# Another order of the steps of all engines, the router bias in a transfer by itself, and 0/1 columns over 128 rows

## The diff under test

All entries of PLACES get other slots, and with them the steps of every engine another order; FILL_ORDER and one slot of TAKE0_AT change too. The router bias, in a semaphore by itself, is fetched ahead of the first weights, and ScalarE no longer waits for both bias transfers before its first step. The 0/1 columns `picks` and the weights' rows `w_rows` grow from 64 rows to 128, the rows added being zeros.

```diff
     "ffn0 0 0": (
-        ("route", 0, 0, 0, 0, 0, 7, 7, 1, 1, 1, 7, 0),
-        ("cut", 0, "dve", 0, 0, 0),
-        ("cut", 1, "dve", 0, 0, 4),
...
+        ("route", 0, 0, 0, 0, 0, 2, 1, 1, 1, 1, 3, 1),
+        ("cut", 0, "dve", 0, 0, 2),
+        ("cut", 1, "dve", 0, 0, 0),
...
     "ffn0 2 0": (
-        ("ln", 2, 1, 7, 0, 8, 11, 11, 12),
-        ("route", 2, 1, 13, 15, 15, 31, 26, 24, 27, 30, 40, 53),
-        ("cut", 13, "dve", 10, 10, 8),
-        ("cut", 15, "pool", 9, 0, 7),
-        ("load", 13, "sp", 1),
-        ("load", 12, "sp", 4),
-        ("end0", 1, 1, 2, 3, 5, 5, 6, 6),
-        ("load", 15, "sp", 4),
-        ("cut", 14, "pool", 10, 3, 8),
-        ("cut", 16, "pool", 12, 3, 18),
-        ("cut", 19, "pool", 12, 16, 25),
+        ("ln", 2, 1, 4, 0, 8, 10, 11, 10),
+        ("load", 13, "sp", 7),
+        ("cut", 16, "pool", 10, 8, 26),
+        ("cut", 13, "dve", 6, 6, 9),
+        ("route", 2, 1, 15, 15, 15, 41, 47, 35, 37, 44, 46, 68),
+        ("end0", 1, 1, 0, 0, 3, 2, 4, 3),
+        ("cut", 15, "pool", 4, 2, 12),
+        ("cut", 17, "pool", 10, 13, 24),
+        ("cut", 18, "dve", 14, 14, 25),
+        ("load", 12, "sp", 2),
+        ("load", 15, "sp", 0),
         ("load", 14, "sp", 3),
-        ("cut", 17, "pool", 12, 18, 24),
-        ("spread", 2, 0, 6, 15),
-        ("cut", 12, "dve", 8, 8, 6),
-        ("cut", 18, "dve", 14, 13, 19),
+        ("spread", 2, 0, 14, 14),
+        ("cut", 19, "pool", 14, 17, 29),
+        ("cut", 14, "pool", 5, 4, 12),
+        ("cut", 12, "dve", 4, 4, 7),
     ),
...
-FILL_ORDER = "qqqqkqkqkkqqkqkqqkqqkqqkqkkqkqqkqkkqkqkqkqkkkkkk"
+FILL_ORDER = "qqqqqkkqkkqqqqkkqqkqkqkqqkkqkqqkqkqkkqkqkqkkkkkk"
...
-TAKE0_AT = (25, 39, 57)
+TAKE0_AT = (25, 39, 56)
...
-        w_rows = sb("w_rows", [2 * E0, HALF], F32R)
-        twice = sb("twice", [2 * E0, E0], F32)
-        picks = sb("picks", [2 * E0, E0, I0], F32R)
+        w_rows = sb("w_rows", [P, HALF], F32R)
+        twice = sb("twice", [P, E0], F32)
+        picks = sb("picks", [P, E0, I0], F32R)
...
             if vt.gf == 0:
-                eng.wait_ge(bias_in, 32)
+                eng.wait_ge(br_in, 16)
...
         def pe_pick(eng, vt, k):
+            if pick_use(vt, k) == 0:
+                eng.wait_ge(rows_zeroed, 2)
...
-                eng.activation(w_rows[:, :], bank7[0:2 * E0, 0:HALF], ACT.Copy).then_inc(pick_hi_ready, 1)
+                eng.activation(w_rows[0:2 * E0, :], bank7[0:2 * E0, 0:HALF], ACT.Copy).then_inc(pick_hi_ready, 1)
...
-                    if vt.v:
-                        eng.wait_ge(hid_ready, vt.v * NU0)
+                    eng.wait_ge(*((hid_ready, vt.v * NU0) if vt.v else (bias_in, 16)))
...
+                eng.wait_ge(rows_zeroed, 1)
...
-            eng.tensor_copy(picks[:, experts, :], twice[:, experts].unsqueeze(2).broadcast_to([2 * E0, E0 // 4, I0])).then_inc(picks_ready, 1)
+            eng.tensor_copy(picks[:, experts, :], twice[:, experts].unsqueeze(2).broadcast_to([P, E0 // 4, I0])).then_inc(picks_ready, 1)
...
             eng.dma_start(wr[:, :], w0[:, WR * P:WR * P + E0]).then_inc(wr_in, 16)
+            eng.dma_start(br[:, :, :], router_bias).then_inc(br_in, 16)
             sp_early(eng, 0)
             eng.dma_start(bias[:, :], biases).then_inc(bias_in, 16)
-            eng.dma_start(br[:, :, :], router_bias).then_inc(bias_in, 16)
             sp_early(eng, 1)
...
-            eng.wait_ge(bias_in, 32)
             run(eng, "act")
...
+            eng.memset(twice[2 * E0:P, :], 0.0).then_inc(rows_zeroed, 1)
+            eng.memset(w_rows[2 * E0:P, :].bitcast(F32), 0.0).then_inc(rows_zeroed, 1)
             run(eng, "dve")
```

More of the change, by code:

```diff
@@ L238 @@
     "start": (
-        ("ln", 0, 0, 14, 7, 14, 21, 16, 15),
+        ("ln", 0, 0, 22, 27, 28, 38, 35, 32),
     ),
     "ffn0 0 0": (
-        ("route", 0, 0, 0, 0, 0, 7, 7, 1, 1, 1, 7, 0),
-        ("cut", 7, "pool", 5, 26, 13),
-        ("cut", 0, "dve", 0, 0, 0),
-        ("cut", 1, "dve", 0, 0, 4),
[L246 to L251, removed]
@@ L252 @@
-        ("spread", 0, 0, 20, 6),
-        ("ln", 0, 1, 0, 0, 0, 3, 2, 2),
-        ("cut", 6, "pool", 10, 18, 15),
+        ("cut", 5, "dve", 5, 9, 16),
+        ("cut", 7, "pool", 10, 27, 6),
+        ("route", 0, 0, 0, 0, 0, 2, 1, 1, 1, 1, 3, 1),
+        ("cut", 0, "dve", 0, 0, 2),
+        ("cut", 1, "dve", 0, 0, 0),
+        ("cut", 3, "dve", 1, 4, 8),
+        ("route", 0, 1, 4, 6, 6, 10, 7, 15, 18, 11, 12, 26),
+        ("cut", 8, "pool", 8, 7, 23),
+        ("cut", 2, "pool", 2, 2, 10),
@@ L255 @@
+        ("ln", 0, 1, 0, 1, 0, 3, 2, 2),
+        ("cut", 6, "pool", 8, 20, 26),
+        ("spread", 0, 0, 14, 1),
+        ("cut", 4, "pool", 1, 4, 3),
     ),
     "ffn0 0 1": (
[L257 to L262, removed]
@@ L263 @@
-        ("spread", 0, 1, 16, 16),
+        ("ln", 1, 0, 1, 10, 5, 7, 8, 7),
+        ("tail0", 0, 0, 0, 0, 0, 0, 0, 0),
+        ("spread", 0, 1, 17, 25),
+        ("qkv", 1, 0, 25, 9, 9, 10, 12, 12, 12, 16, 13, 13, 14, 14, 14, 14, 16, 16, 16, 17, 22, 32, 53, 46, 49),
+        ("cut", 9, "pool", 7, 10, 1),
+        ("cut", 10, "pool", 8, 32, 19),
+        ("cut", 11, "dve", 4, 7, 6),
     ),
     "ffn0 2 0": (
-        ("ln", 2, 1, 7, 0, 8, 11, 11, 12),
-        ("route", 2, 1, 13, 15, 15, 31, 26, 24, 27, 30, 40, 53),
@@ L295 @@
-        ("ln", 3, 0, 2, 3, 5, 7, 8, 7),
-        ("spread", 2, 1, 5, 8),
+        ("cut", 21, "pool", 0, 0, 11),
+        ("cut", 20, "pool", 0, 0, 1),
+        ("cut", 26, "pool", 6, 2, 8),
+        ("cut", 28, "pool", 16, 36, 20),
+        ("route", 3, 0, 10, 11, 11, 13, 14, 28, 18, 13, 36, 38),
+        ("cut", 23, "pool", 0, 0, 9),
+        ("tail0", 2, 0, 0, 1, 1, 0, 1, 0),
+        ("cut", 24, "pool", 9, 1, 6),
+        ("cut", 22, "pool", 0, 0, 0),
+        ("ln", 3, 0, 2, 0, 3, 7, 7, 8),
@@ L297 @@
+        ("spread", 2, 1, 4, 4),
+        ("cut", 27, "dve", 14, 16, 25),
+        ("cut", 25, "pool", 23, 23, 42),
     ),
     "ffn1 3 0": (
[L299 to L304, removed]
+        ("route", 3, 1, 25, 26, 27, 28, 31, 56, 45, 43, 42, 66),
+        ("cut", 31, "pool", 5, 22, 25),
@@ L305 @@
+        ("tail0", 2, 1, 1, 4, 4, 3, 5, 6),
+        ("ln", 3, 1, 6, 10, 10, 13, 14, 17),
+        ("cut", 29, "pool", 14, 19, 38),
+        ("cut", 30, "pool", 6, 35, 8),
     ),
     "ffn1 3 1": (
[3 rows of a table removed]
[3 rows of a table added]
     ),
     "ffn1 5 0": (
-        ("route", 5, 1, 23, 23, 24, 26, 28, 36, 41, 26, 13, 45),
-        ("end1", 4, 1, 1, 3, 1, 4, 5, 3, 6, 10),
-        ("ln", 5, 1, 15, 18, 16, 20, 19, 20),
+        ("ln", 5, 1, 15, 22, 19, 22, 21, 21),
+        ("end1", 4, 1, 3, 4, 5, 5, 6, 5, 8, 12),
+        ("route", 5, 1, 24, 23, 24, 27, 30, 42, 32, 20, 8, 45),
@@ L315 @@
     ),
     "ffn1 5 1": (
-        ("tail1", 5, 0, 3, 4, 4, 4, 4, 5, 3, 1, 8, 4, 11, 13),
-        ("store", 5, 0, 22),
+        ("tail1", 5, 0, 2, 2, 2, 3, 3, 6, 0, 4, 5, 11, 9, 11),
+        ("store", 5, 0, 29),
     ),
     "attn0": (
[L321 to L326, removed]
@@ L327 @@
-        ("bias", 1, 1, 11),
-        ("qkv", 1, 1, 5, 6, 5, 6, 6, 5, 6, 7, 9, 6, 7, 9, 9, 10, 9, 9, 10, 13, 13, 13, 13, 16, 18),
+        ("tail0", 0, 1, 0, 1, 2, 4, 2, 2),
+        ("bias", 1, 1, 15),
+        ("ln", 2, 0, 51, 49, 54, 65, 65, 54),
+        ("route", 2, 0, 66, 66, 54, 69, 83, 79, 74, 86, 59, 70),
+        ("bias", 1, 0, 5),
+        ("end0", 1, 0, 39, 44, 46, 43, 53, 45),
+        ("ln", 1, 1, 2, 4, 3, 5, 4, 4),
+        ("qkv", 1, 1, 3, 6, 6, 7, 7, 7, 7, 7, 10, 9, 8, 9, 9, 10, 9, 9, 10, 11, 13, 15, 14, 17, 19),
@@ L329 @@
     ),
     "attn1": (
[3 rows of a table removed]
[L334 to L338, removed]
[3 rows of a table added]
+        ("bias", 4, 1, 37),
+        ("bias", 4, 0, 0),
+        ("route", 5, 0, 41, 45, 44, 56, 46, 60, 58, 38, 38, 45),
+        ("ln", 5, 0, 28, 23, 31, 40, 31, 36),
+        ("qkv1", 4, 1, 5, 6, 5, 6, 7, 5, 7, 8, 9, 8, 8, 9, 8, 7, 10),
     ),
@@ L340 @@
     "end": (
-        ("store", 5, 1, 0),
-        ("tail1", 5, 1, 10, 10, 10, 14, 19, 19, 25, 25, 27, 31, 33, 27),
+        ("store", 5, 1, 5),
+        ("tail1", 5, 1, 4, 7, 7, 8, 8, 8, 3, 7, 12, 16, 27, 23),
     ),
 }
-FILL_ORDER = "qqqqkqkqkkqqkqkqqkqqkqqkqkkqkqqkqkkqkqkqkqkkkkkk"
+FILL_ORDER = "qqqqqkkqkkqqqqkkqqkqkqkqqkkqkqqkqkqkkqkqkqkkkkkk"
 NEGATE_AT = (2, 5, 10, 13, 19, 25, 33, 42)
@@ L519, in build @@
         own = slice(I0, 2 * I0)
-        wr_in, wr_hi_ready, wr_lo_ready, heads_out, x_in_sem, consts_in, bias_in, row_in = map(sem, ("wr_in", "wr_hi_ready", "wr_lo_ready", "heads_out", "x_in_sem", "consts_in", "bias_in", "row_in"))
+        wr_in, br_in, wr_hi_ready, wr_lo_ready, heads_out, x_in_sem, consts_in, bias_in, row_in = map(sem, ("wr_in", "br_in", "wr_hi_ready", "wr_lo_ready", "heads_out", "x_in_sem", "consts_in", "bias_in", "row_in"))
         down_in = [sem(f"w0_down_in{g}") for g in range(-(-NU0 // LOAD))]
@@ L527, in build @@
```

(2 more changed lines are left out.)

## The program it belongs to

```python
x = x + 0.5 * ffn0(layernorm(x))   # 32 experts of width 64, weights of the top 8, and a shared expert
x = x + attn0(layernorm(x))        # 16 heads of 8, causal softmax
x = x + 0.5 * ffn0(layernorm(x))
x = x + 0.5 * ffn1(layernorm(x))   # 8 experts of width 512, softmax over masked scores
x = x + attn1(layernorm(x))        # 16 heads of 8, relu kernel, a layernorm inside
x = x + 0.5 * ffn1(layernorm(x))

# ffn0, for T tokens x
aff = sigmoid(x @ Wr + br);  top_v, top_i = top_k(aff, 8)
w_full[t, top_i] = top_v / (sum(top_v) + 1e-9)
shared = (silu(x @ Wg_s + bg_s) * (x @ Wu_s + bu_s)) @ Wd_s + bd_s
down[e] = (silu(x @ Wg[e] + bg[e]) * (x @ Wu[e] + bu[e])) @ Wd[e] + bd[e]
out = shared + sum_e w_full[:, e] * down[e]
```

## The kernel as it stood

| | |
|---|---|
| time, median of 3 runs | 342.56 us (341.85 to 343.67) |
| the profiled execution: its own time | 340.76 us |
| its span, slowest of 8 cores | 339.0 us (the fastest core 332.4) |
| PE busy | 297.5 us, 88% of the span |
| DVE, ACT, POOL busy | 235.2, 215.2, 101.3 us |
| granted TensorE clock, mean of that core | 0.978 |
| chain that ended last, by engine | PE 59%, DVE 15%, issue 8%, DMA 7%, ACT 6%, POOL 4% |
| mean of a 128-row, 256-column product, low part of the layernorm output (L640) | 289 ns |

### One profiled run, no edit

How to read it: one execution, slowest core, us unless ns; L and a number is a source line. 1 busy time by engine, 2 the same in 40 slices (tenths; PEclk the granted TensorE clock), 3 DMA queues, 4 the chain that set the end, 5 groups by cost and what they waited for, 6 DMA issues and landing times.

```text
span 339.0 us, 7331 instructions; the slowest of 8 cores (332.4 to 339.0 us)
## 1 busy us (share of the span) xinstructions
PE 297.5 (88%) x2388; PEld 252.5 (74%) x2388; DVE 235.2 (69%) x598; ACT 215.2 (63%) x416; POOL 101.3 (30%) x124
## 2 busy tenths in 40 slices
PE   2699999977999859698788999999989997999994
PEld 2578798966666638587677899999856555999994
DVE  2675487988877546377676778767755767897673
ACT  3674255646544634167646889777758794888882
POOL 4432022014221120044602262643430040735323
PEclk9999999999999996789999999999999999999999
DMA  6942305000000102738575130220000000200300
GB/s 134 291 134 52 76 19 106 3 0 3 2 0 2 46 4 66 148 90 214 139 174 135 55 119 1 65 65 0 2 0 2 2 3 31 97 2 26 117 3 15
DMA packets 18278, 20.72 MB, mean 61 GB/s; under 512 B 3650, under 2 KB 14274, under 8 KB 18242
## 3 DMA queue, kind: packets, MB, share of 16 engines
q1 hardware_dynamic: 18242, 20.25, 22.6%
HBM read 19.33 MB, written 0.92 MB: 60 GB/s over the span
## 4 chain that ended last, share of the span: by engine, by line
PE 59%; DVE 15%; issue 8%; DMA 7%; ACT 6%; POOL 4%; SPq 1%; POOLq 0%; ACTq 0%; DVEq 0%
PE pair L635 11%; PE pair L641 10%; PE pair L640 10%; PE pair L770 6%; DMA wb<-weights 4%; DVE rmax L1368 2%; PE pair L921 2%; PE pair L891 2%; PE bank L635 2%; PE bank L942 2%; PE bank L641 2%; PE bank L640 2%; PE bank L977 1%; DVE h_lo L1265 1%; PE pair L961 1%
## 5 line engine op out<-in xcount | busy, mean ns | idle before, releaser
L635 PE MATMUL pair<-xnT_hi,w_hi 128*128 128x256 f32 x226 | 77.1, 341 | 3.4 <-DVE w_lo L1154 3.1
L640 PE MATMUL pair<-xnT_lo,w_hi 128*128 128x256 f32 x218 | 62.9, 289 | 0.0
L641 PE MATMUL pair<-xnT_hi,w_lo 128*128 128x256 f32 x218 | 62.9, 289 | 0.0
L1265 DVE TENSOR_TENSOR h_lo<-hid,h_hi 128x512 fp32r<-128x512 f32 x56 | 43.6, 783 | 12.2 <-ACT h_hi L1088 11.7
L1084 ACT ACTIVATE hid<-pair,bias 128x256 f32<-128x256 f32 x104 | 47.3, 475 | 7.4 <-PE pair L641 5.7
L1080 ACT ACTIVATE gate<-pair,bias 128x256 f32<-128x256 f32 x64 | 29.2, 471 | 32.4 <-PE pair L641 24.9
L635 PEld LDWEIGHTS pair<-xnT_hi,w_hi 128*128 128x128 f32 x226 | 45.4, 201 | 5.7 <-issue 3.2
L770 PE MATMUL pair<-hid,w_down 128*128 128x256 f32 x128 | 40.0, 403 | 5.0 <-DVE hid L1259 4.7
L640 PEld LDWEIGHTS pair<-xnT_lo,w_hi 128*128 128x128 f32 x218 | 43.4, 199 | 1.2
L641 PEld LDWEIGHTS pair<-xnT_hi,w_lo 128*128 128x128 f32 x218 | 43.1, 198 | 0.0
L635 PE MATMUL pair<-h_hi,w_hi 128*128 128x256 f32 x128 | 37.8, 296 | 0.6 <-DVE h_lo L1265 0.3
(11 more groups left out here) (223 smaller groups left out, 675.9 us busy)
## 6 DMA issues: line engine op xcount, KB each, us to landing
wb<-weights SPq DMA_DIRECT2D x20, 256.0 KB, 5.0
stage<-in_w SPq DMA_DIRECT2D x16, 256.0 KB, 4.5
wb<-weights SPq DMA_DIRECT2D x8, 512.0 KB, 4.8
early<-in_w SPq DMA_DIRECT2D x8, 256.0 KB, 6.8
w_down<-in_w SPq DMA_DIRECT2D x4, 256.0 KB, 6.8
stage<-in_wa SPq DMA_DIRECT2D x4, 256.0 KB, 6.0
heads<-aT SPq DMA_DIRECT2D x2, 256.0 KB, 2.2
x<-in_x SPq DMA_DIRECT2D x2, 128.0 KB, 3.6
```

The source lines that it names most:

```text
L635: eng.matmul(o, w_hi_, v_hi, start=start, stop=False, **kw)
L640: eng.matmul(o, w_hi_, v_lo, start=False, stop=False, **kw)
L641: return eng.matmul(o, w_lo_, v_hi, start=False, stop=stop, **kw)
L1265: return eng.tensor_tensor(two(h_lo, m), hidden_pair(vt, p), two(h_hi, m).bitcast(F32), ALU.subtract)
```

## Measured

The kernel now needs 1.9% more time.

The changed kernel takes 349.49 us (347.26 to 350.63, 4 runs) against 342.81 us for the kernel before in the same runs: ratio 1.019, 95% interval 1.013 to 1.0245. It is 6.7 us slower. A few executions in which the cores of a die were granted a lower clock took longer; the ratios and intervals here leave them out.

The account below looks back on a forecast made before the run. PE was taken to bound the kernel, busy 88% of the span, with only its 41 us of waiting to win. The terms 0.4 + 0.7 + 1.0 = 2.1 us off 342.56 gave about 340.4 us, range 334.5 to 345.0.

Parts of the forecast that it names:

- The start: ScalarE's first copy of the layernorm output, released by the router bias after 0.93 us idle: 0.4 us won and carried through.
- The end of the first attention: Third visit: its starting transpose 2 or 3 us earlier, but the projection, moved to slot 4, waits 2.9 us against 2.71.
- the second half's layernorm and router: Later in the third visit's stage: they come about 3 us earlier, from which 0.7 us is taken.
- The 0/1 products: PE's 24 products with 64 rows, 329 ns against 289 ns with 128 rows: padding gives back 24 x 0.04 = 1.0 us.
- The other stages: Stages reordered without a cause the prediction could price: nothing taken.
- The way to the other side: Earlier projection's stall, slow products behind it, a late cut elsewhere: about 345 us; chance of slower by over 0.5%: 0.21.

## Afterwards

### Why the prediction was wrong

It said 340.4 us, range 334.5 to 345.0; 349.5 was measured.

The main cause of the 6.7 us is one entry of the table of slots, `("spread", 2, 0, ...)` in the third feed-forward visit (`ffn0 2 0`). The transfer that spreads the router's weights over the rows, for the ninth to the twelfth of the visit's expert pairs, was moved from slot 6 to slot 14, behind all eight weight loads of that stretch. Loads that wait for a stage buffer held SyncE for 13.7 us, the spread was issued at 149.1 us in place of 138.2 and landed at 157.2, VectorE waited 4.0 us for it, and TensorE 3.4 us behind VectorE. With that entry alone put back the kernel took 346.2 us; with that entry alone put into the kernel before, that one took 352.3 us against 343.4. The other half, 3 us, is shared by the new order of the second visit with the first attention and of the stages behind the third visit: with the third visit's old order and either of these also put back the kernel took 343.4 and 344.1 us, where the kernel before took 343.0. Which steps cost it there stays open.

Point by point:

- The start, with the router bias fetched earlier, was taken as 0.4 us: right, and a little small. The first gate product comes 0.85 us earlier on the slowest core, the first visit 0.6 us on average, and the wait for the first weight cut stayed (3.09 us against 3.15). That the gain carries through to the end is not shown.
- The end of the first attention was to come 2 or 3 us earlier, with the projection behind it no less stalled: right as a mechanism. The transpose that starts it came 0.9 us behind the third visit's first low product (130.15 us), where it had come 4.0 us behind it (128.42 us). The projection waited 3.23 us (forecast 2.9, before 2.71). Putting the whole third visit back did not beat putting back the spread alone (346.26 and 346.22 us), so the earlier stall costs nothing that was measured.
- From that, 0.7 us were to be won by the second half's layernorm and router: failed. The layernorm's statistics came earlier (142.05 us, before 143.53), but its transpose on TensorE did not (150.88 and 150.95 us). The router's entry itself moves its product from slot 13 to slot 15, which the diff shows and the prediction passed over. With the spread alone put back, that product still came 26.5 us behind the visit's start, as a mean over the cores, where it had come 23.4 us behind it. In the changed kernel it also stood behind products that waited for the late spread: the router's weights were written out at 167.8 us on the slowest core, in the kernel before at 162.0.
- The 0/1 products padded to 128 rows were to give back 24 x 0.04 us: the size of one is right, 291 ns against 329, or 0.9 us for 24; but in the first 45 us the waits ahead of them grew from 0.2 to 0.9 us, so that not all of it reaches the kernel's time. (The 289 ns it was read against is the mean of the whole span; in the same first 45 us such a product took 298 ns.) With the old order and only this and the bias transfer new the kernel took 342.2 us, ratio 0.9959 with an interval of 0.9917 to 1.0001; a gain of 1.4 us for the two would fit it, and so would none.
- "The other stages are reordered without a cause that I can price; I take nothing": the step that failed. One such cause stood in the third visit itself, in the diff, and could have been priced from the trace of the kernel before. There the spread was issued at 138.2 us, the next four loads were held until 148.0 and issued by 152.4. An entry that moves the spread behind them makes it come at 149 to 152 us, some ten later, and it took 7.5 us to land: 156 us or later, where VectorE used it at 151.4.
- The way to the other side named the projection's stall, slow products behind it and a late cut, and gave 345 us. The direction was right; the cause was neither. The stall with slow products behind it was there on all eight cores, and in the kernel before on seven of them.

Part of the price is the clock. On the slowest core TensorE's products were fast for another 1.3 us behind the wait for the late spread and then ran at the lower level of 1.2 GHz (granted clock 0.50): a pair of experts took 2.14 us in place of 1.24. So it went on four of the eight cores, whose waits were 3.1 to 4.5 us. Behind the next visit's wait of 2.66 us they were slow at once: two units took 4.43 us, and with the clock back 2.27 us, so that by these rows this wait cost some 2.2 us on top of its own length. In the kernel before the clock fell at neither place on any core; its granted clock from 175 to 200 us was 1.00, in the changed kernel 0.86. That the late spread brings about the next visit's wait is not shown: it is a wait for another transfer, and with the whole third visit put back it was 2.1 us as a mean over the cores (2.5 in the changed kernel, 1.3 before). The Trainium skill, "TensorE: Matmul & The Clock Gate", section "What's actually happening", says that the throttled state is the default and that activity releases it; the traces agree, since on the slowest core the clock came back behind unbroken products (176.6 to 182.8 us).

A transfer's place in the queue of the engine that issues it counts as much here as its size. The Trainium skill, "Perfetto Trace Analysis", section "DMA Instruction — HWDGE (DVE, Sync)", says that on trn2 the DMA engines do not themselves wait for semaphores; the trace agrees as far as it goes, with the spread issued 0.1 us after the last of the eight loads ahead of it (149.09 and 148.98 us).

### What to carry to other kernels

Where a table gives the order of an engine that issues transfers, read its whole column as one queue: for each entry that moves, ask which of the entries it passes can wait, for how long the trace shows them waiting, and when its own data is needed. A load that waits for a free buffer holds back everything behind it, a transfer with nothing left to wait for included: here the spread was issued 10.9 us later. And put to a stall of TensorE not its length alone but also what the products behind it take until the clock is back, by rows of the same kernel, where they show that the clock fell.

### What the runs showed that I had not expected

- The clock can fall after the wait and not in it: behind the wait of 3.40 us the products of 157.8 to 158.9 us were still 0.12 us apart, and from 159.05 on they ran at half speed. Behind the shorter wait of 2.66 us they were slow from the first.
- The 24 products with the 0/1 matrix take a median of 369 ns with 64 rows and 282 ns with 128, zeros added, each over the whole kernel. The wider matrix is built in the same time: POOL's four copies take 607 ns at 64 rows and 614 ns at 128.
- The same late spread costs 9.0 us in the old order and 3.3 us in the new: in the old one the loads ahead of it are held three microseconds longer, and DVE waits 8.47 us in place of 3.96.
